# A fused state-space layer on 8 cores: products with C in a ring of their own, sums and norm steps at other places of the schedule

## The chip, the cores and the metric

The kernel runs on all 8 cores of one Trainium2 chip. Each core takes one sequence of the batch (4096 rows of 1024 numbers) and shares nothing with the others. The metric is the device time in microseconds of the slowest core; lower is better. A core has five engines that matter here: TensorE (PE, the matrix products), VectorE (DVE), ScalarE (ACT), GpSimd (POOL), and SyncE (SP), which issues all DMAs. Each works through its own list of instructions in order and waits on semaphores.

## The reference

```python
x = x + attn_a(layernorm(x))      # h = A*h + B_w x per position (128 states), y = C_w h + D*x
x = x + ffn(layernorm(x))         # 1024x1024, weights -1/0/+1 times a scale
x = x + attn_b(layernorm(x))      # the heavy part, below
x = x + ffn(layernorm(x))
# attn_b: xz = x @ W_in; depthwise conv over 4 positions, silu; dt, B, C from W_x and W_dt
# for each of 2048 channels and 16 states, along the sequence:
#   h = exp(dt*A)*h + (dt*x)*B ;  y = sum over the 16 states of h*C
# y = (y + x*D) * silu(z) ;  out = y @ W_out
```

## The kernel before

The sequence is cut into 8 chunks of 512 positions (`TC`). In a chunk the 2048 channels are 16 tiles of 128; two tiles make a pair, so there are 8 pairs (`NP`), and each pair has 16 states (`NST`). One pair and one state is a step: 8 x 8 x 16 = 1024 steps. A step `s = (c, p, n)` does this:

- `bC` (SP) brings C's row, broadcast to 128 partitions, into a ring of four tiles; every second step `bB` brings two rows of B.
- `e` (ACT, L877, twice): the decay exp(dt*A) of each tile, into `ps_dec`, a ring of three PSUM tiles.
- `u0` (DVE, L1066) and `u1` (POOL, L922), once in two steps: the products of dt*x with two rows of B, one instruction for each tile of the pair.
- `s` (DVE, L1075, twice): the scan of 512 positions, out of `ps_dec` and the product, into the pair `H(s)` of `s_ring`.
- `cc` (ACT, L882): saves the last column of both scans for the next chunk; not in the last chunk, which has none after it.
- `z` (POOL, L930): H(s) times C, one instruction of 128x1024, written in place over H(s). It waits for `bC`, for the second scan and for `cc`, because it destroys what `cc` reads.
- `zs` (PE, L749): adds both halves to `ps_y` with the identity as weights (four passes recorded for one step). It waits for `z`.

`H(s)` is `pair(s_ring, s % 6)`, six pairs. The scan of step s waits (L1073) for `zs` of step s-6.

After state 15 of a pair, `yg` (DVE, L1091, twice) multiplies `ps_y` by the gate; then `dx` (ACT, L869, twice) starts `ps_y` anew with the skip term x*D, and only then may `zs` of the next pair's state 0 run.

Beside the steps each chunk does other work for its neighbours: output product, norm, ffn and store of chunk c-1 (`oa`, `ob`, norm `D`, `fm`, `yo`), and for chunk c+1 three norms (`A`, `B`, `C`), the first scan layer, the ffn, then projection, convolution and `x_dbl` of all 16 tiles (`ix`, `cv`, `xd`). These pieces are placed in 256 slots a chunk, two slots a step. `Plan` keeps an estimated load per slot for PE, ACT and DVE (tables `PE_US`, `ACT_US`, `DVE_US`, a slot is 2.0) and puts a piece in the first slot where no engine gets later than `LIMIT`. A norm of two blocks of rows is `sq` (ACT, L771), `ve` (ACT, L776), `rs` (POOL, L911, the power -0.5), `nb` (ACT, L780, which waits for `rs`), `app` (ACT, L787), `tp` (PE, L664), `te` (ACT, L796); `place_norm` sets the slots.

`order` yields all stages in one list; each engine runs its own stages of that list in that order. So what stands ahead of an instruction on its engine is set by `order` and `place_chunk` alone.

## Time and profile before

| what | us |
|---|---|
| three runs: median (lowest to highest) | 4258.34 (4251.72 to 4434.76) |
| the profiled execution's own time | 4252.47 |
| its span, core 0, the slowest of 8 | 4250.9 |
| spans of the other cores | 4198.1 to 4236.2 |
| PE / DVE / ACT / POOL busy | 3427.5 / 3562.5 / 2529.6 / 3645.2 |

The span goes from the first to the last instruction of the slowest core. Busy is the union of an engine's instructions. The time of a chunk is read here as the time from its first product `z` to the next chunk's first; there are 300.0 us ahead of the first product and 67.4 us behind the last.

### The profile page before, as it was taken

To read this page: it belongs to the slowest core of one execution; us is meant where nothing else is said; L and a number is where in the kernel's file an instruction comes from. 1 tells how busy PE (TensorE), PEld (TensorE's weight loads), DVE (VectorE), ACT (ScalarE), POOL (GpSimd) and SP (SyncE) were. 2 spreads that over 40 slices of the span, in tenths; PEclk is the share of its full clock that TensorE was granted. 3 is DMA by queue.
4 is the path that set the end of the run, shared out by engine and by line. 5 is a ranking of instruction groups with operands and counts; after the bars stand their busy time and mean duration, and the time that the engine had idled before them with its cause. 6 is when DMAs were issued, how large, how long until landed. Compare 5 with 4: busy or idle time off the path is not lost.

```text
span 4250.9 us, 60228 instructions; the slowest of 8 cores (4198.1 to 4250.9 us)
## 1 busy us (share of the span) xinstructions
PE 3427.5 (81%) x11140; PEld 1439.2 (34%) x11140; DVE 3562.5 (84%) x3767; ACT 2529.6 (60%) x4899; POOL 3645.2 (86%) x1617
## 2 busy tenths in 40 slices
PE   1557887878988889888988789887898889886767
PEld 1223332333333333333333333333333333332223
DVE  5128898988999889888988889988899889999993
ACT  2337665567656765567655676567655776564552
POOL 0239999989999989988999889998999889999993
PEclk9779999999999999999999999998999899999999
DMA  3785877767667576865777687776866778778773
GB/s 104 243 264 165 215 186 176 188 183 201 187 180 214 165 202 180 184 195 168 205 177 193 170 195 190 179 207 160 213 184 189 195 171 209 184 195 188 161 178 103
DMA packets 328645, 791.48 MB, mean 186 GB/s; under 512 B 37011, under 2 KB 56723, under 8 KB 321299
## 3 DMA queue, kind: packets, MB, share of 16 engines
q1 hardware_dynamic: 328278, 787.63, 70.9%
q14 instruction: 264, 2.16, 0.2%
q8 instruction: 103, 1.69, 0.2%
HBM read 736.64 MB, written 50.86 MB: 185 GB/s over the span
## 4 chain that ended last, share of the span: by engine, by line
PE 39%; DVE 15%; issue 15%; DMA 12%; POOL 10%; ACT 7%; DVEq 1%; SPq 1%; ACTq 0%; POOLq 0%
PE ps_y L749 19%; DVE s_ring L1075 9%; DMA s_ring<-bcr 6%; POOL s_ring L930 5%; POOL s_ring L922 4%; ACT ps_dec L877 3%; DVE s_ring L1066 2%; PE ps_b L712 2%; PE ps_a L712 2%; PE ps_a L703 2%; PE ps_b L703 2%; PE ps_b L694 2%; PE ps_a L694 1%; DMA s_w<-wlin_t 1%; PE ps_a L741 1%
## 5 line engine op out<-in xcount | busy, mean ns | idle before, releaser
L930 POOL TENSOR_TENSOR s_ring<-s_ring 128x1024 f32<-128x1024 f32 x1024 | 2400.6, 2360 | 291.8 <-ACT s_Hcar L882 198.2
L749 PE MATMUL ps_y<-s_ring,s_ident 128*128 128x512 f32 x4096 | 2072.6, 639 | 327.5 <-POOL s_ring L930 269.3
L1075 DVE TENSOR_TENSOR_SCAN s_ring<-ps_dec,s_Hcar,s_ring 128x512 f32<-128x512 f32 x1792 | 2212.9, 1268 | 136.7 <-ACT ps_dec L877 88.3
L877 ACT ACTIVATE ps_dec<-s_dt,s_Aneg 128x512 f32<-128x512 f32 x2048 | 1393.7, 686 | 338.2 <-DVE s_ring L1075 335.4
L749 PEld LDWEIGHTS ps_y<-s_ring,s_ident 128*128 128x128 f32 x4096 | 794.2, 203 | 1245.9 <-issue 1192.4
L922 POOL TENSOR_TENSOR s_ring<-s_ring 128x1024 f32<-128x1024 f32 x512 | 1208.9, 2361 | 7.2 <-DMA s_ring<-bcr 7.2
L1066 DVE TENSOR_TENSOR s_ring<-ps_v,s_ring 128x1024 f32<-128x1024 f32 x512 | 613.4, 1198 | 6.8 <-DMA s_ring<-bcr 6.8
L882 ACT COPY s_Hcar<-s_ring 128x2 f32<-128x2 f32 x896 | 168.8, 188 | 401.1 <-DVE s_ring L1075 400.2
L1075 DVE TENSOR_TENSOR_SCAN s_ring<-ps_dec,s_ring 128x512 f32<-128x512 f32 x256 | 301.4, 1209 | 20.7 <-POOL s_ring L922 10.9
L1091 DVE SCALAR_TENSOR_TENSOR s_yg<-s_zg,ps_y 128x512 bf16<-128x512 f32 x128 | 82.0, 682 | 117.3 <-PE ps_y L749 117.1
L907 POOL CAST s_yg<-s_ring 128x4096 bf16<-128x4096 f32 x12 | 43.2, 3600 | 147.8 <-DMA s_ring<-Win 109.6
L664 PE MATMUL ps_a<-s_identb,s_xln 128*128 128x128 bf16 x512 | 51.0, 259 | 132.0 <-ACT s_xln L787 121.9
L741 PE MATMUL ps_a<-s_xm,s_winz 128*128 128x512 bf16 x504 | 125.6, 394 | 38.7 <-DMA s_winz<-win_t 29.2
L741 PE MATMUL ps_b<-s_xm,s_winz 128*128 128x512 bf16 x520 | 129.0, 393 | 27.5 <-DMA s_winz<-win_t 20.0
L712 PE MATMUL ps_b<-s_xm,s_winx 128*128 128x512 bf16 x504 | 126.8, 397 | 17.5 <-DMA s_winx<-win_t 11.8
L694 PE MATMUL ps_b<-s_w,s_xm 128*128 128x512 bf16 x520 | 126.3, 387 | 12.6 <-ACT s_xm L796 6.6
L703 PE MATMUL ps_a<-s_w,s_yg 128*128 128x512 bf16 x528 | 125.8, 384 | 11.0 <-DMA s_w<-wlin_t 11.0
L860 ACT COPY ps_dec<-s_dt 128x512 f32<-128x512 f32 x128 | 75.3, 588 | 98.5 <-DVE s_ring L1075 98.3
L712 PE MATMUL ps_a<-s_xm,s_winx 128*128 128x512 bf16 x520 | 126.8, 388 | 8.2 <-DMA s_winx<-win_t 5.7
L694 PE MATMUL ps_a<-s_w,s_xm 128*128 128x512 bf16 x504 | 121.8, 385 | 11.6 <-ACT s_xm L796 5.8
L1046 DVE SCALAR_TENSOR_TENSOR s_xc<-s_xc,ps_b 128x512 f32<-128x512 f32 x65 | 43.8, 673 | 103.3 <-ACT s_xc L834 103.1
L869 ACT ACTIVATE ps_y<-s_xc,s_Db 128x512 f32<-128x512 f32 x128 | 87.2, 681 | 70.7 <-DVE s_yg L1091 70.5
(154 smaller groups left out, 2896.1 us busy)
## 6 DMA issues: line engine op xcount, KB each, us to landing
s_ring<-bcr SPq DMA_DIRECT2D x512, 512.0 KB, 5.0
s_ring<-bcr SPq DMA_DIRECT2D x1024, 256.0 KB, 5.8
s_w<-wlin_t SPq DMA_DIRECT2D x48, 1024.0 KB, 8.1
s_winx<-win_t SPq DMA_DIRECT2D x128, 256.0 KB, 5.3
s_winz<-win_t SPq DMA_DIRECT2D x128, 256.0 KB, 6.2
s_x<-x SPq DMA_DIRECT2D x32, 512.0 KB, 4.6
s_ring<-Win SPq DMA_DIRECT2D x8, 2048.0 KB, 12.4
park<-s_x SPq DMA_DIRECT2D x32, 512.0 KB, 5.0
```

The source lines that it names most:

```text
L694: last = pe.matmul(ps[:, :], x_t(c)[:, TC * i + 128 * b:TC * i + 128 * (b + 1)], tile(s_w[h], i), start=(i == 0), stop=(i == KD - 1))
L703: last = pe.matmul(ps[:, :], YG(c, KD * e + i)[:, 128 * b:128 * (b + 1)], tile(s_w[e], i), start=(e == 0 and i == 0), stop=(e == 1 and i = ...
L712: last = pe.matmul(ps[:, :], s_wx[j % 2][:, 128 * i:128 * (i + 1)], tile(x_t(c), i), start=(i == 0), stop=(i == KD - 1))
L741: last = pe.matmul(ps[:, :], s_wz[jj][:, 128 * i:128 * (i + 1)], tile(x_t(c), i), start=(i == 0), stop=(i == KD - 1))
L749: last = pe.matmul(tile(ps_y, jj), s_ident[:, :], H(step_no(c, p, n))[:, jj, :], start=False, stop=(n == NST - 1), skip_group_check=True)
L869: act.activation(tile(ps_y, jj), XC(c, j), AF.Identity, scale=s_Db[:, j:j + 1]).then_inc(sem[k], 1)
L877: act.activation(DEC(*st), tile(s_dt[p % 2], jj), AF.Exp, scale=s_Aneg[:, a:a + 1]).then_inc(sem[k], 1)
L882: act.copy(s_Hcar[:, a:a + 2], H(step_no(c, p, n))[:, :, TC - 1]).then_inc(sem[k], 1)
L922: pool.tensor_tensor(UU(q, 1), both(V1), BB(q), ALU.mult).then_inc(sem[k], 1)
L930: pool.tensor_tensor(H(s), H(s), both(CB(s)), ALU.mult).then_inc(sem[k], 1)
L1066: v.tensor_mul(UU(q, 0), both(ps_v[:, :]), BB(q)).then_inc(sem[k], 1)
L1075: v.tensor_tensor_scan(H(s)[:, jj, :], DEC(*("e", c, p, n, jj)), U(s, jj), s_Hcar[:, a:a + 1] if c else 0.0, ALU.mult, ALU.add).then_inc(s ...
```

## The change

Products get pairs of their own: `H` becomes a ring of three pairs, and `Z`, three pairs, holds what `z` makes of them. All twelve tiles are those that the six pairs had. `z` no longer waits for `cc`; it waits for `zs` of step s-3. A scan waits for `z` of step s-3 and `cc` of step s-3, not for `zs` of step s-6. The products with B stay on the two rings of two pairs that they had.

In a step, `zs` now stands ahead of the slots' other work on PE, not behind it; `cc` stands behind the first `e` on ACT; `yg` stands half a step earlier; the first `dx` stands half a step earlier. `NORM_WAIT` puts `nb` at least five slots behind `ve`, where it was two. The planner's own loads follow these places.

```diff
+NORM_WAIT = 5
...
-            self.load["PE"][s] = {5: 0.0, 7: 3.9}.get(s % 32, 1.95 if s % 2 else 0.0)
+            self.load["PE"][s] = {4: 0.0, 6: 3.9}.get(s % 32, 0.0 if s % 2 else 1.95)
...
-            if s >= slot and late > LIMIT[name] and (name != "PE" or s % 2 == 0):
+            limit = 0.9 if name == "PE" and s % 32 == 3 else LIMIT[name]
+            if s >= slot and late > limit and (name != "PE" or s % 2):
...
             plan.put(s + 1, ("rs", c, w, b // 2))
+            s += NORM_WAIT
             for k in (b - 1, b):
-                t = max([s + 2] + [t + 1 for t in tp[:max(0, k - 1)]])
+                t = max([s] + [t + 1 for t in tp[:max(0, k - 1)]])
...
             yield ("bC",) + steps[i + 1]
+        if n == 3:
+            yield ("zs",) + steps[i - 3]
+        if n != 2 and i >= 2:
+            yield ("zs",) + steps[i - 2]
         if i:
             yield ("z",) + steps[i - 1]
...
         for jj in range(2):
-            if jj == 0 and i and steps[i - 1][0] + 1 < nch:
-                yield ("cc",) + steps[i - 1]
...
-            if (n, jj) in ((2, 1), (3, 0)):
-                yield ("dx", c, p, n - 2)
+            if n == 2:
+                yield ("dx", c, p, jj)
             yield ("s", c, p, n, jj)
             if jj == 0 and not even and q + 1 < len(batches):
                 yield ("u0",) + batches[q + 1]
+            if jj == 0 and i and steps[i - 1][0] + 1 < nch:
+                yield ("cc",) + steps[i - 1]
...
-            if jj == 0 and n == 2 and i > NST:
+            if jj == 1 and n == 1 and i > NST:
                 for k in range(2):
-                    yield ("yg",) + steps[i - 3][:2] + (k,)
+                    yield ("yg",) + steps[i - 2][:2] + (k,)
             yield from tl.get(slot + jj, ())
-            if jj == 1 and n == 3:
-                yield ("zs",) + steps[i - 3]
-            if jj == 1 and n != 2 and i >= 2:
-                yield ("zs",) + steps[i - 2]
...
-    H = lambda s: pair(s_ring, s % 6)
+    H = lambda s: pair(s_ring, s % 3)
+    Z = lambda s: pair(s_ring, 3 + s % 3)
...
-                        if c + 1 < NCH:
-                            pool.wait_ge(*after("cc", c, p, n))
-                        pool.tensor_tensor(H(s), H(s), both(CB(s)), ALU.mult).then_inc(sem[k], 1)
+                        if s >= 3:
+                            pool.wait_ge(*after("zs", *step(s - 3)))
+                        pool.tensor_tensor(Z(s), H(s), both(CB(s)), ALU.mult).then_inc(sem[k], 1)
...
-                        if s >= 6 and jj == 0:
-                            v.wait_ge(*after("zs", *step(s - 6)))
+                        if s >= 3 and jj == 0:
+                            v.wait_ge(*after("z", *step(s - 3)))
+                            if step(s - 3)[0] + 1 < NCH:
+                                v.wait_ge(*after("cc", *step(s - 3)))
```

PE, chunk 3, where its pair 3 ends and pair 4 begins. L749 is a step's sum (x2 is one step); the other lines are the neighbours' work. Before:

```order
L749 MATMUL ps_y<-s_ring,s_ident 128x512 x6
L664 MATMUL ps_b<-s_identb,s_xln 128x128 x8
L664 MATMUL ps_a<-s_identb,s_xln 128x128 x8
L749 MATMUL ps_y<-s_ring,s_ident 128x512 x2
L712 MATMUL ps_b<-s_xm,s_winx 128x512 x8
L749 MATMUL ps_y<-s_ring,s_ident 128x512 x2
L741 MATMUL ps_a<-s_xm,s_winz 128x512 x8
L721 MATMUL ps_b<-s_dlow,s_wdt 128x512
L723 MATMUL ps_b<-s_xbs,s_dg 128x512 x4
L749 MATMUL ps_y<-s_ring,s_ident 128x512 x4
```

The same place of the changed kernel, whose sums are L753:

```order
L753 MATMUL ps_y<-s_ring,s_ident 128x512 x2
L698 MATMUL ps_b<-s_w,s_xm 128x512 x8
L698 MATMUL ps_a<-s_w,s_xm 128x512 x8
L753 MATMUL ps_y<-s_ring,s_ident 128x512 x2
L698 MATMUL ps_b<-s_w,s_xm 128x512 x8
L753 MATMUL ps_y<-s_ring,s_ident 128x512 x2
L745 MATMUL ps_a<-s_xm,s_winz 128x512 x8
L753 MATMUL ps_y<-s_ring,s_ident 128x512 x4
```

In both pieces the two rows x2 ahead of the last are the sums of states 14 and 15, and the row x4 is states 0 and 1 of the next pair. The sums moved ahead of two slots' other work: the gate's product (L741, now L745) is followed at once by the row x4, where a convolution (L721, L723) stood between them. The neighbours' work runs later in the chunk now, so other pieces of it stand here.

DVE at the same place, before. L1075 is a scan, L1066 a product with B, L1091 the two `yg`:

```order
L1066 TENSOR_TENSOR s_ring<-ps_v,s_ring 128x1024
L1075 SCALAR_TENSOR_TENSOR s_ring<-ps_dec,s_Hcar,s_ring 128x512 x2
L1091 SCALAR_TENSOR_TENSOR s_yg<-s_zg,ps_y 128x512 x2
L1075 SCALAR_TENSOR_TENSOR s_ring<-ps_dec,s_Hcar,s_ring 128x512 x2
L1066 TENSOR_TENSOR s_ring<-ps_v,s_ring 128x1024
```

And now, with scans at L1081, products at L1070, `yg` at L1097, and the ffn's sums at L1037:

```order
L1070 TENSOR_TENSOR s_ring<-ps_v,s_ring 128x1024
L1081 SCALAR_TENSOR_TENSOR s_ring<-ps_dec,s_Hcar,s_ring 128x512
L1097 SCALAR_TENSOR_TENSOR s_yg<-s_zg,ps_y 128x512 x2
L1081 SCALAR_TENSOR_TENSOR s_ring<-ps_dec,s_Hcar,s_ring 128x512
L1037 SCALAR_TENSOR_TENSOR s_x,s_stC<-ps_a,s_thr,s_x 128x512
```

Two scans stood between the product with B and `yg`; one does now.

ACT a few steps ahead of that place, before, in norm `C` of chunk 4. L776 is `ve`, L780 `nb`, L882 `cc`, L877 `e`:

```order
L776 ACTIVATE s_stC<-s_stC,s_konst 128x2
L882 COPY s_Hcar<-s_ring 128x2
L877 ACTIVATE ps_dec<-s_dt,s_Aneg 128x512 x2
L780 ACTIVATE s_stC<-s_stC 128x1
L787 ACTIVATE s_xln<-s_x,s_stC 128x1024
L780 ACTIVATE s_stC<-s_stC 128x1
L882 COPY s_Hcar<-s_ring 128x2
L877 ACTIVATE ps_dec<-s_dt,s_Aneg 128x512
```

And in the changed kernel, a few slots later, for the first two blocks of the same norm (above it is its last two; `ve` is L780, `nb` L784, `cc` L886, `e` L881, `dx` L873, `zt` L894, `sq` L775):

```order
L780 ACTIVATE s_stC<-s_stC,s_konst 128x2
L881 ACTIVATE ps_dec<-s_dt,s_Aneg 128x512 x2
L873 ACTIVATE ps_y<-s_xc,s_Db 128x512
L886 COPY s_Hcar<-s_ring 128x2
L881 ACTIVATE ps_dec<-s_dt,s_Aneg 128x512
L873 ACTIVATE ps_y<-s_xc,s_Db 128x512
L881 ACTIVATE ps_dec<-s_dt,s_Aneg 128x512
L886 COPY s_Hcar<-s_ring 128x2
L894 ACTIVATE s_zg<-ps_a,s_konst 128x512
L775 ACTIVATE s_junk,s_stC<-s_x,s_stC 128x1024
L881 ACTIVATE ps_dec<-s_dt,s_Aneg 128x512
L784 ACTIVATE s_stC<-s_stC 128x1
```

Two decays stood between `ve` and `nb`; four stand there now, and `cc` comes behind its step's first decay.

## Rows read from the trace of the kernel before

**Rows 1.** The page's first line.
```profile
span 4250.9 us, 60228 instructions; the slowest of 8 cores (4198.1 to 4250.9 us)
```
**Rows 2.** Windows, chunks 0, 1, 2, 7: length, busy of each engine (instructions), clock, DMA.
```profile
300.04:774.29 474.25, 381.88 (x1170) 156.20 (x1171) 416.69 (x431) 303.74 (x609) 448.60 (x199) 0.93 0.71 185
774.29:1262.44 488.15, 421.51 (x1394) 179.85 (x1393) 438.46 (x458) 315.80 (x628) 450.48 (x202) 0.94 0.68 190
1262.44:1754.22 491.78, 421.42 (x1392) 178.36 (x1389) 439.53 (x458) 316.23 (x629) 450.37 (x201) 0.94 0.68 188
...
3730.24:4183.54 453.30, 333.61 (x874) 129.63 (x874) 407.52 (x388) 231.67 (x346) 440.46 (x193) 0.95 0.75 176
```
**Rows 3.** The source view of L930: durations, and what ended POOL's idle time before it.
```profile
L930 POOL TENSOR_TENSOR s_ring<-s_ring x1024: 2331/2356/2437, 300.0 to 4181.2; 128x1024 f32<-128x1024 f32 x171
...
  ACT s_Hcar L882: 198.2, 146
  DMA s_ring<-bcr: 72.8, 45
  DVE s_ring L1075: 18.4, 11
```
**Rows 4.** Waits of DVE within chunk 2: total us, times, longest.
```profile
DVE s_yg L1091 <- PE ps_y L749: 16.8, 7, 5.1
DVE s_ring L1075 <- ACT ps_dec L877: 10.1, 6, 3.3
DVE s_zg L1080 <- ACT s_zg L890: 7.7, 6, 2.6
```
**Rows 5.** Timeline of POOL in chunk 7: start, us, engine, line, [idle before].
```profile
4100.71 2.39 POOL L922 TENSOR_TENSOR s_ring<-s_ring 128x1024 f32<-128x1024 f32 x1
4103.01 4.70 POOL L930 TENSOR_TENSOR s_ring<-s_ring 128x1024 f32<-128x1024 f32 x2
4107.63 2.39 POOL L922 TENSOR_TENSOR s_ring<-s_ring 128x1024 f32<-128x1024 f32 x1
```
**Rows 6.** Timeline of all engines in chunk 3, around a pair's end.
```profile
2004.03 3.62 DVE L1075 TENSOR_TENSOR_SCAN s_ring<-ps_dec,s_Hcar,s_ring 128x512 f32<-128x512 f32 x3
...
2007.59 0.69 POOL L911 TENSOR_TENSOR s_stC<-s_stC,s_konst 128x2 f32<-128x2 f32 x1
...
2008.37 0.29 ACT L780 ACTIVATE s_stC<-s_stC 128x1 f32<-128x1 f32 x1 [3.01 <-POOL s_stC L911]
...
2010.15 0.18 ACT L882 COPY s_Hcar<-s_ring 128x2 f32<-128x2 f32 x1
...
2010.47 2.35 POOL L930 TENSOR_TENSOR s_ring<-s_ring 128x1024 f32<-128x1024 f32 x1 [2.19 <-ACT s_Hcar L882]
...
2011.15 1.28 DVE L1075 TENSOR_TENSOR_SCAN s_ring<-ps_dec,s_Hcar,s_ring 128x512 f32<-128x512 f32 x1 [3.51 <-ACT ps_dec L877]
...
2013.03 3.13 PE L749 MATMUL ps_y<-s_ring,s_ident 128*128 128x512 f32 x4
2013.47 2.45 DVE L1075 TENSOR_TENSOR_SCAN s_ring<-ps_dec,s_Hcar,s_ring 128x512 f32<-128x512 f32 x2
...
2017.72 1.88 PE L749 MATMUL ps_y<-s_ring,s_ident 128*128 128x512 f32 x4
...
2019.85 1.29 DVE L1091 SCALAR_TENSOR_TENSOR s_yg<-s_zg,ps_y 128x512 bf16<-128x512 f32 x2 [3.94 <-PE ps_y L749]
```
**Rows 7.** Waits of PE for products within chunk 2.
```profile
PE ps_y L749 <- POOL s_ring L930: 21.1, 17, 3.7
```
**Rows 8.** The same within chunk 7.
```profile
PE ps_y L749 <- POOL s_ring L930: 94.3, 63, 3.7
```
**Rows 9.** Timeline of POOL in the stretch ahead of the first step.
```profile
158.78 0.69 POOL L911 TENSOR_TENSOR s_stC<-s_stC,s_konst 128x2 f32<-128x2 f32 x1
...
166.19 0.69 POOL L911 TENSOR_TENSOR s_stC<-s_stC,s_konst 128x2 f32<-128x2 f32 x1 [6.72 <-ACT s_stC L776]
169.21 3.60 POOL L907 CAST s_yg<-s_ring 128x4096 bf16<-128x4096 f32 x1 [2.34 <-DMA s_ring<-Win]
```

More of the change, by code:

```diff
@@ L44, in __init__ @@
         for s in range(slots if scan else 0):
-            self.load["PE"][s] = {5: 0.0, 7: 3.9}.get(s % 32, 1.95 if s % 2 else 0.0)
-            self.load["ACT"][s] = (0.92 if s % 2 == 0 else 0.72) + {5: 0.7, 6: 0.7, 26: 0.6, 27: 0.6}.get(s % 32, 0.0)
-            self.load["DVE"][s] = 1.27 + (1.26 if s % 4 == 2 else 0.0) + {4: 1.35, 27: 0.65, 28: 0.65}.get(s % 32, 0.0)
+            self.load["PE"][s] = {4: 0.0, 6: 3.9}.get(s % 32, 0.0 if s % 2 else 1.95)
+            self.load["ACT"][s] = (0.92 if s % 2 == 0 else 0.72) + {4: 0.7, 5: 0.7, 26: 0.6, 27: 0.6}.get(s % 32, 0.0)
+            self.load["DVE"][s] = 1.27 + (1.26 if s % 4 == 2 else 0.0) + {3: 1.35, 27: 0.65, 28: 0.65}.get(s % 32, 0.0)
     def put(self, slot, *stages):
@@ L748, in _ @@
                         for jj in range(2):
-                            last = pe.matmul(tile(ps_y, jj), s_ident[:, :], H(step_no(c, p, n))[:, jj, :], start=False, stop=(n == NST - 1), skip_group_check=True)
+                            last = pe.matmul(tile(ps_y, jj), s_ident[:, :], Z(step_no(c, p, n))[:, jj, :], start=False, stop=(n == NST - 1), skip_group_check=True)
                         last.then_inc(sem[k], 1)
```

## The prediction

> **What bounds the kernel now.** I read the time per chunk first. The first products of chunks 1 and 7 start at 774.29 and 3730.24 us, so the six chunks 1 to 6 take 2956 us, 492.7 each; chunk 0 takes 474.3 and chunk 7 takes 453.3 [rows 2]. The 300.0 us ahead and 67.4 behind make up the span of 4250.9 [rows 1, 2].
>
> In chunks 1 and 2 POOL is busy for 450.4 us, DVE for 439, PE for 421, ACT for 316 [rows 2]. So POOL idles 42 us in an average chunk and DVE 54. Neither is full, both are near it, and the rest is what they wait for. POOL has no other work than products (192 large ones a chunk), so the floor of a chunk is some 450 us as long as POOL does them.
>
> Next, POOL's waits. Ahead of the product with C it idles 198.2 us over 146 waits until ACT's `cc`, 72.8 us until C's row has landed, and 18.4 us until a scan [rows 3]. Chunk 7 has no `cc`; there POOL's products stand back to back, 4103.01 - 4100.71 = 2.30 us apart, 6.92 for two steps [rows 5], and the chunk takes 453.3 us for 440.5 us of POOL. It has also less work beside the steps (DVE 407.5, PE 333.6) [rows 2], so it is a bound and not a forecast for the others.
>
> Third, how a `cc` wait arises. In chunk 3 ACT has `nb` in its queue, which needs POOL's `rs`; ACT stands 3.01 us, `cc` comes behind it at 2010.15, and the product starts at 2010.47 after POOL has idled 2.19 us. The scans that it needs had ended by 2007.65 (2004.03 + 3.62). The same stop of ACT keeps the next decay from DVE, which idles 3.51 us [rows 6]. Then `yg` waits 3.94 us for PE: the product of state 15 was ready at 2012.82 (2010.47 + 2.35), PE started its sum at 2017.72, with state 14's sum and a slot's work in between, and ended it at 2019.60 [rows 6]. Chunk 2's sums of these DVE waits are 16.8 us for `yg`, 10.1 for decays, 7.7 for the gate's tanh [rows 4].
>
> **The change part by part.** *Product without `cc`.* What goes is 198.2 us of POOL waiting, in chunks 0 to 6. What is late next is the scan itself. At the least a wait still saves the copy and its way, 0.2 to 0.3 us, 146 x 0.25 = 37 us in all; at the most all 198. In rows 6 the full 2.19 us go, since the scan had ended 2.8 us earlier. The instance is nearer to the upper end, but it is a long wait, and short ones hold mostly the scan. I take three quarters, 150 us, if DVE can follow.
>
> *Can DVE follow?* With 150 us less a chunk would take 471 us, and DVE would have 32 us of idle time in it in place of 54. So some 20 us of DVE's waits must go as well. `yg`: its sum now stands two slots' work earlier on PE. In rows 6 it could start at 2012.9 and end near 2014.9 in place of 2019.6, and the scan ahead of the new place of `yg` ends at 2015.92 - 1.2 = 2014.7. I take about 1 us of wait a pair in place of 2.1 (16.8 / 8), 8 us a chunk saved; bounds 0 and 16.8. Decays: `nb` stands three slots later, some 5 us at 492.7 / 256 = 1.92 us a slot, more than the 3.01 us of rows 6; I take 7 of chunk 2's 10.1 us [rows 4], bounds 0 and 10.1. `cc` behind the first decay brings each decay about 0.3 us forward, 2 us more a chunk. The earlier `yg` brings `dx` and the gate forward, 1 or 2 us. Together 19 us. POOL's side and DVE's side so meet at about 470: POOL 450.4 + 18 (C's row 9, scans 9), DVE 439 + 31. I take 469.
>
> *Scan waits for the product three steps before.* Two scans ahead, DVE can't go. At the even step the product with B on POOL, which it needs anyway, stands behind that product. At the odd step the product in question is POOL's next, 2.31 us after it [rows 5], while the even step's two scans take 2.4 (3.62 / 3 each) [rows 6]. Cost 0, since POOL then has two products in hand. If it did hold DVE by 0.15 us at each of 448 odd steps, it would be 67 us at most.
>
> *Product waits for the sum three steps before.* Between the end of product s-3 and the start of s lie at least three products, 6.9 us [rows 5], for a sum of 1.9 us. The cover fails where PE stands: in rows 6 state 14's sum ends at 16.16 (2013.03 + 3.13), while its product ended near 2007.6; state 1 of the next pair could then start 1 us late. That stop of PE waits for the norm, which is now asked for later, so I take 1 us a chunk, inside the 18; the bound is 5 us a chunk.
>
> *PE.* It does the same work, 421 us of 469. The same number of sums stands in the same cyclic order, but each now gates the slots' work one product later.
>
> *Ends.* Ahead of the first step both `rs` of norm `C` of chunk 0 now stand behind POOL's fourth cast, which ends at 172.8; the later one was at 166.19 [rows 9], so that norm may end 6.6 us later. Casts and loads of weights still run until the first step and hide part of it; I take +4, bounds -8 and +12. The tail gets its first ffn product ahead of the last two transposes: -1. Chunk 7 has no `cc`: 0. Chunk 0 idles 25.7 us on POOL: -13, about half.
>
> *Sum.* 6 x (469 - 492.7) = -142; -13; +4 - 1; together -152. The profiled execution took 4252.5, 1.6 above its span. The calmer two of the three runs are 4251.7 and 4258.3, so I set 4252.5 - 152 = 4100 as the time, 3.7% below.
>
> **A rule against it.** The product takes 2331 to 2437 ns over all 1024 [rows 3], with DVE busy for 89% of chunk 2 and 90% of chunk 7 [rows 2]. The Trainium skill ("GPSIMD: programming the Q7 cores", Limitations) says that GpSimd shares an SBUF port with VectorE, with contention possible; the more closely the two run side by side, the more that would cost. "SBUF — State Buffer" (Who interferes with whom) narrows it to VectorE instructions with two SBUF inputs or in a 2-port mode. By the first page alone the gain would shrink, by the second it wouldn't, as scans and products with B take one input from PSUM. The spread of 4% in the row goes with the second. The floor of 450 stays.
>
> **The rivals.** (1) *POOL fills up:* the DVE waits vanish with ACT's, and every chunk looks like chunk 7. Then 450.4 + 5 = 455 a chunk: 6 x -37.7 - 20 = -246, 4007 us. For it: chunk 7's back-to-back products. Against it: DVE would have 16 us of idle time left, and the gate and the C rows alone take that.
>
> (2) *DVE keeps its waits:* POOL meets the scans where it met `cc`. DVE 439 + 43 = 482 a chunk: 6 x -10.7 - 8 = -72, 4180 us. For it: decays and gate wait for ACT and PE, which the ring doesn't touch. Against it: rows 6, where they have one cause with `cc`.
>
> (3) *PE becomes the bound, slower:* PE now waits for the newest product before each slot's work, and ACT and DVE get transposes, projections and gates late. In chunk 2 PE waits 21.1 us for products [rows 7], in chunk 7, with little else to do, 94.3 [rows 8]. Chunk 2 is 421.4 busy and 70.4 idle, so 49 us are other waits. With w for products a chunk is 421 + 49 + w if nothing else shrinks: slower from w = 22 on, over 2% slower from w = 35. At w = 40, 6 x 18 + 10 = +118, 4370 us. Against it: the wait comes in exchange for waits behind it, and the planner's load knows the new place.
>
> (4) *The table doesn't do what it says:* the norms, stretched by three slots each, end so late that the next chunk's first decays wait. Chunk 7's limits don't hold that, and I see the last of that work still ahead of its use; about 4250.
>
> **How the numbers follow.** Chances: forecast 0.56, (1) 0.13, (2) 0.20, (3) 0.07, (4) 0.04. A measurement can tell about 2%, 85 us: faster is below 4173. The forecast and (1) lie there, 0.69, with a small part of (2), which straddles the line: 0.05 of its 0.20. Within 2% are the rest of (2), most of (4) and the mildest part of (3). So 0.72, 0.20, 0.08. The range takes (1) nearly whole and (2) to beyond its middle: 4010 to 4215. The forecast's own range is 4050 to 4160.
>
> **What would show it.** Right: no wait of POOL for ACT's copy; POOL busy for 95 to 97% of chunks 1 to 6; waits of the product for the scan 5 to 12 us a chunk, for C's row 8 to 15; `yg` waiting 1 us a pair; ACT's wait for `rs` near nothing. Wrong in size: scans take the whole place of `cc` at POOL (2). Wrong in kind: PE's waits for products above 35 us a chunk (3), products that wait for PE at L753 or scans that wait for products at L934 by more than 5 us a chunk, a span of the first 300 us that grows by over 12, or products over 2.44 us.

## The result, and the profile after

The changed kernel takes 4305.24 us, in the profiled execution and as the median of all five; the three that are compared lie between 4291.65 and 4305.24. The ratio to the kernel before is 1.0098, with a 95% interval of 1.0079 to 1.0117: slower by 1%. The forecast was 4100 us, in a range of 4010 to 4215. It was wrong in size and in sign. Executions in which one half of the chip ran slow are left out of every comparison here, and where only one execution was left no ratio is given.

The wait for ACT's copy is gone, as forecast. The time went up all the same. Here are the page's first line, its part 1 and part 4, and the row of the products:

```profile
span 4303.7 us, 61252 instructions; the slowest of 8 cores (4235.8 to 4303.7 us)
PE 3430.8 (80%) x11140; PEld 1421.7 (33%) x11140; DVE 3577.8 (83%) x3767; ACT 2526.9 (59%) x4899; POOL 3646.4 (85%) x1617
PE 31%; DMA 21%; POOL 15%; issue 13%; DVE 11%; ACT 5%; SPq 2%; DVEq 1%; ACTq 0%; POOLq 0%
L934 POOL TENSOR_TENSOR s_ring<-s_ring 128x1024 f32<-128x1024 f32 x1024 | 2406.6, 2369 | 341.1 <-DMA s_ring<-bcr 229.4
```

The engines do the same work as before, to 16 us. In the chain that ended last, DMA now holds 21%; in the kernel before that line reads:

```profile
PE 39%; DVE 15%; issue 15%; DMA 12%; POOL 10%; ACT 7%; DVEq 1%; SPq 1%; ACTq 0%; POOLq 0%
```

The windows by chunk, which answer to [rows 2] (chunks 0, 2 and 7; chunk 1 begins at 799.10):

```profile
303.29:799.10 495.81, 388.80 (x1168) 155.99 (x1168) 417.48 (x430) 303.13 (x608) 448.94 (x200) 0.92 0.80 177
1298.40:1802.40 504.00, 422.13 (x1396) 176.65 (x1396) 441.21 (x457) 315.31 (x628) 450.38 (x201) 0.95 0.73 185
...
3785.50:4238.40 452.90, 337.77 (x874) 130.51 (x874) 409.73 (x388) 230.03 (x346) 440.75 (x193) 0.94 0.75 176
```

Chunks 1 to 6 take (3785.50 - 799.10) / 6 = 497.7 us each, where they took 492.7. Chunk 0 is 21.6 us longer, chunk 7 as long as before (0.4 us shorter). The stretch ahead is 3.3 us longer and the tail 2.1 shorter. Together that is 30.4 + 21.6 - 0.4 + 3.3 - 2.1 = 52.8 us, the difference of the spans. POOL's 450.4 us a chunk did not move, so the time is in POOL's waits. The source view of the products, which answers to [rows 3]:

```profile
L934 POOL TENSOR_TENSOR s_ring<-s_ring x1024: 2331/2360/2501, 303.3 to 4236.0; 128x1024 f32<-128x1024 f32 x171
...
  DMA s_ring<-bcr: 229.4, 109
  DVE s_ring L1081: 63.4, 53
  PE ps_y L753: 45.8, 27
```

Read the three rows against [rows 3]. ACT's 198.2 us are gone. C's row went from 72.8 to 229.4, scans from 18.4 to 63.4, and 45.8 for the new wait for a sum came in. The sum went from 289.4 to 338.6: up by 49, beside 53 of span. In chunk 2 alone C's row costs 47.2 of the 504 us, where it cost 4.6 before:

```profile
POOL s_ring L934 <- DMA s_ring<-bcr: 47.2, 19, 6.5
```

So the question is why the rows of C come late, when the change touches none of their instructions. The timeline of chunk 2 shows one case. The rows of POOL, then SP's issues, then PE's, of one stretch:

```profile
1617.60 2.35 POOL L934 TENSOR_TENSOR s_ring<-s_ring 128x1024 f32<-128x1024 f32 x1 [2.02 <-DMA s_ring<-bcr]
...
1629.13 2.36 POOL L934 TENSOR_TENSOR s_ring<-s_ring 128x1024 f32<-128x1024 f32 x1
1637.99 2.35 POOL L934 TENSOR_TENSOR s_ring<-s_ring 128x1024 f32<-128x1024 f32 x1 [6.50 <-DMA s_ring<-bcr]
```
```profile
1615.65 0.32 SPq L609 DMA_DIRECT2D s_ring<-bcr  x1
1627.64 0.32 SPq L570 DMA_DIRECT2D s_winx<-win_t  x1
1628.11 0.32 SPq L603 DMA_DIRECT2D s_ring<-bcr  x1
1628.52 0.38 SPq L609 DMA_DIRECT2D s_ring<-bcr  x1
```
```profile
1618.14 3.57 PE L745 MATMUL ps_b<-s_xm,s_winz 128*128 128x512 bf16 x8 [3.55 <-DMA s_winz<-win_t]
1621.51 4.33 PE L753 MATMUL ps_y<-s_ring,s_ident 128*128 128x512 f32 x8
1625.67 1.89 PE L716 MATMUL ps_a<-s_xm,s_winx 128*128 128x512 bf16 x8
```

L609 issues a row of C, L603 two rows of B, L570 a tile of the projection's weights `wx`, which must wait until the projection `ix` (L716) two tiles back has read the buffer. The product at 1637.99 uses the row issued at 1628.52. That row's buffer was free at 1619.95, when the product four steps back ended (1617.60 + 2.35). SP could not issue it, because ahead of it in its list stood the load at L570, and that waited for L716. L716 stood behind 4.33 us of sums, and these behind the gate's product (L745), ahead of which PE had itself stood 3.55 us for a load of weights; it ended at 1627.56. SP issued L570 at 1627.64, then B's 512 KB, then C's row, 8.6 us after its buffer was free. It then took over 9 us to land behind B's transfer, and POOL stood 6.50 us. (The 2.02 us at 1617.60 have the same form: that product's row was issued at 1607.09, 7.7 us after its buffer was free.)

SP computes nothing, and the page gives it no busy time, so only its own waits show this. Waits of SP by line, before:

```profile
SPq L597 <- DVE s_ring L1066: 999.7, 384, 6.7
...
SPq L565 <- PE ps_b L712: 138.8, 48, 16.7
SPq L565 <- PE ps_a L712: 123.9, 53, 8.5
```

and after:

```profile
SPq L601 <- DVE s_ring L1070: 1124.8, 343, 7.9
...
SPq L569 <- PE ps_b L716: 218.7, 54, 12.4
SPq L569 <- PE ps_a L716: 213.3, 56, 12.3
```

At the weights' load SP stands 432 us in place of 263. While it stands there, or at B's buffer (L601), no row of C is issued, whether its buffer is free or not.

Counted over all rows of C in the trace, 221 of 1020 are issued over 4 us after their buffer came free, 119 before, and ahead of their products stand 189 of POOL's 229 us (47 of 73 before). Sorted by where SP stood longest meanwhile, POOL's waits for C's rows are 80.2 us behind the load of `wx` (7.8 before), 47.7 behind loads of the layers' weights (L556; 10.7 before), and 43.4 behind loads of x, which wait for a store of y (L533; 21.3 before). So the load of `wx` is the largest of these holds and not the only one.

The medians from issue to landing on the page, before and after, first B's rows and then C's:

```profile
s_ring<-bcr SPq DMA_DIRECT2D x512, 512.0 KB, 5.0
s_ring<-bcr SPq DMA_DIRECT2D x1024, 256.0 KB, 5.8
```
```profile
s_ring<-bcr SPq DMA_DIRECT2D x512, 512.0 KB, 5.8
s_ring<-bcr SPq DMA_DIRECT2D x1024, 256.0 KB, 6.9
```

C's row, half as long as B's transfer, lands later, and got 1.1 us slower. The 6.9 us are the median of all rows. In the trace the 541 rows issued within 1 us of B's transfer have a median of 7.35 us, the others 6.39.

### The profile page after: what moved, and what is told of

Read it like the earlier page. It is cut to its first block, busy times and chain, and to the rows that moved or that the text cites. A ratio compares the mean times of both kernels' runs of the same rounds, so it can differ in the third digit from the quotient of the medians.

```text
span 4303.7 us, 61252 instructions; the slowest of 8 cores (4235.8 to 4303.7 us)
## 1 busy us (share of the span) xinstructions
PE 3430.8 (80%) x11140; PEld 1421.7 (33%) x11140; DVE 3577.8 (83%) x3767; ACT 2526.9 (59%) x4899; POOL 3646.4 (85%) x1617
## 4 chain that ended last, share of the span: by engine, by line
PE 31%; DMA 21%; POOL 15%; issue 13%; DVE 11%; ACT 5%; SPq 2%; DVEq 1%; ACTq 0%; POOLq 0%
PE ps_y L753 15%; DMA s_ring<-bcr 12%; POOL s_ring L934 11%; DVE s_ring L1081 6%; POOL s_ring L926 4%; DMA s_winz<-win_t 3%; ACT ps_dec L881 2%; DVE s_ring L1070 2%; DMA y<-s_x 2%; PE ps_a L745 2%; PE ps_a L707 2%; PE ps_b L716 2%; PE ps_b L745 1%; PE ps_b L707 1%; PE ps_a L716 1%
## 5 line engine op out<-in xcount | busy, mean ns | idle before, releaser
L934 POOL TENSOR_TENSOR s_ring<-s_ring 128x1024 f32<-128x1024 f32 x1024 | 2406.6, 2369 | 341.1 <-DMA s_ring<-bcr 229.4
L753 PE MATMUL ps_y<-s_ring,s_ident 128*128 128x512 f32 x4096 | 2064.0, 634 | 503.5 <-POOL s_ring L934 487.7
L1081 DVE TENSOR_TENSOR_SCAN s_ring<-ps_dec,s_Hcar,s_ring 128x512 f32<-128x512 f32 x1792 | 2224.4, 1269 | 115.3 <-POOL s_ring L934 61.2
L881 ACT ACTIVATE ps_dec<-s_dt,s_Aneg 128x512 f32<-128x512 f32 x2048 | 1391.7, 685 | 652.1 <-DVE s_ring L1081 649.6
L753 PEld LDWEIGHTS ps_y<-s_ring,s_ident 128*128 128x128 f32 x4096 | 774.4, 200 | 1431.9 <-issue 1385.1
L926 POOL TENSOR_TENSOR s_ring<-s_ring 128x1024 f32<-128x1024 f32 x512 | 1214.3, 2372 | 16.8 <-DMA s_ring<-bcr 16.8
L1070 DVE TENSOR_TENSOR s_ring<-ps_v,s_ring 128x1024 f32<-128x1024 f32 x512 | 612.8, 1197 | 1.7 <-DMA s_ring<-bcr 1.5
L1081 DVE TENSOR_TENSOR_SCAN s_ring<-ps_dec,s_ring 128x512 f32<-128x512 f32 x256 | 302.8, 1209 | 32.4 <-POOL s_ring L934 14.1
L745 PE MATMUL ps_a<-s_xm,s_winz 128*128 128x512 bf16 x504 | 145.5, 441 | 82.6 <-DMA s_winz<-win_t 48.7
L745 PE MATMUL ps_b<-s_xm,s_winz 128*128 128x512 bf16 x520 | 143.6, 426 | 79.6 <-DMA s_winz<-win_t 39.8
L886 ACT COPY s_Hcar<-s_ring 128x2 f32<-128x2 f32 x896 | 159.1, 178 | 0.0
L1097 DVE SCALAR_TENSOR_TENSOR s_yg<-s_zg,ps_y 128x512 bf16<-128x512 f32 x128 | 81.8, 681 | 81.6 <-PE ps_y L753 81.3
L716 PE MATMUL ps_b<-s_xm,s_winx 128*128 128x512 bf16 x512 | 130.9, 402 | 14.2 <-DMA s_winx<-win_t 11.9
L716 PE MATMUL ps_a<-s_xm,s_winx 128*128 128x512 bf16 x512 | 125.6, 389 | 7.9 <-DMA s_winx<-win_t 7.8
L873 ACT ACTIVATE ps_y<-s_xc,s_Db 128x512 f32<-128x512 f32 x128 | 87.1, 681 | 71.1 <-DVE s_yg L1097 70.8
L864 ACT COPY ps_dec<-s_dt 128x512 f32<-128x512 f32 x128 | 75.3, 588 | 78.6 <-DVE s_ring L1081 78.0
L707 PE MATMUL ps_b<-s_w,s_yg 128*128 128x512 bf16 x480 | 112.6, 379 | 5.9 <-DMA s_w<-wlin_t 4.2
```

Source lines behind the costliest of these rows:

```text
L707: last = pe.matmul(ps[:, :], YG(c, KD * e + i)[:, 128 * b:128 * (b + 1)], tile(s_w[e], i), start=(e == 0 and i == 0), stop=(e == 1 and i = ...
L716: last = pe.matmul(ps[:, :], s_wx[j % 2][:, 128 * i:128 * (i + 1)], tile(x_t(c), i), start=(i == 0), stop=(i == KD - 1))
L745: last = pe.matmul(ps[:, :], s_wz[jj][:, 128 * i:128 * (i + 1)], tile(x_t(c), i), start=(i == 0), stop=(i == KD - 1))
L753: last = pe.matmul(tile(ps_y, jj), s_ident[:, :], Z(step_no(c, p, n))[:, jj, :], start=False, stop=(n == NST - 1), skip_group_check=True)
L873: act.activation(tile(ps_y, jj), XC(c, j), AF.Identity, scale=s_Db[:, j:j + 1]).then_inc(sem[k], 1)
L881: act.activation(DEC(*st), tile(s_dt[p % 2], jj), AF.Exp, scale=s_Aneg[:, a:a + 1]).then_inc(sem[k], 1)
```

## The experiments

The theory after the result (T): the ring does its work, but the new order holds SP in front of C's rows, and the rows behind B's transfer are too late to fill POOL's new freedom. The rivals: the ring's own waits (for sums and scans) took the gain; the sums ahead of PE's work made PE the bound; the longer norm distance costs. Twelve kernels ran. The 246 us for C's rows in the expectations are all of POOL's waits for broadcast rows, 229.4 for C's and 16.8 for B's.

### 1. The ring alone, the order alone

The first has only the ring split, on the order before:

```diff
-    H = lambda s: pair(s_ring, s % 6)
+    H = lambda s: pair(s_ring, s % 3)
+    Z = lambda s: pair(s_ring, 3 + s % 3)
...
-                        if c + 1 < NCH:
-                            pool.wait_ge(*after("cc", c, p, n))
-                        pool.tensor_tensor(H(s), H(s), both(CB(s)), ALU.mult).then_inc(sem[k], 1)
+                        if s >= 3:
+                            pool.wait_ge(*after("zs", *step(s - 3)))
+                        pool.tensor_tensor(Z(s), H(s), both(CB(s)), ALU.mult).then_inc(sem[k], 1)
...
```

> The kernel before, with only the rings changed: products into Z, the scan waits for product and copy of step s-3, the product waits for the sum of step s-3; order of all stages, planner and norm as before. Theory T (C's rows are late because the new order of PE's work holds and bunches SyncE's issues): the ring alone keeps its gain, 4150 to 4210 us, POOL waits for C's row 80 to 130 us, mean landing of C's rows near 6.2 us. Rival R (the new waits between scan, product and sum of step s-3 cost what the copy's wait gave): 4250 to 4320 us, with POOL's waits for PE's sums above 10 us a chunk.

Ratio 1.0004, interval 0.9972 to 1.0035: nothing. The theory's 4150 to 4210 us failed; the rival's range holds, with 126.6 / 8 = 15.8 us a chunk for sums. The source view of its products:

```profile
  PE ps_y L750: 126.6, 68
  DMA s_ring<-bcr: 115.7, 67
  DVE s_ring L1078: 51.8, 57
```

294 us of waits in place of 289. The 198 us of ACT were exchanged for the sums (126.6), more C rows (+43) and more scans (+33). With `zs` behind the slots' work, three product pairs do not always cover it. So late rows of C are not the new order's doing alone: the ring by itself lets them count for more.

The second is the changed kernel with these hunks undone: the new order on the old ring.

> The changed kernel with the old ring: six pairs, product in place and waiting for the copy. Order, planner's loads and the norm's distance as changed. Theory T: the order is what costs: 4300 to 4360 us, POOL waits for C's row about 150 to 250 us and for the copy 50 to 120 us. Rival R: the order is harmless or helps, 4180 to 4250 us, with waits for C's row near the 80 us of before.

Ratio 1.0233, interval 1.0103 to 1.0363. The order alone, sums, copy, norm distance and planner's loads together, makes the kernel slower.

ACT's copy costs POOL 228.8 us, where 50 to 120 had been expected. And C's rows are late without the ring too (156.2 where the kernel before has 72.8), and SP stands 418 us at the weights' load. On this order the ratio goes from 1.0233 to 1.0098 with the ring, but the two intervals overlap.

### 2. The sums back behind the slots' work

The changed kernel with `zs`, `yg`, `dx` and the planner's load for them at their old places:

```diff
...
-        if n == 3:
-            yield ("zs",) + steps[i - 3]
-        if n != 2 and i >= 2:
-            yield ("zs",) + steps[i - 2]
...
-            if jj == 1 and n == 1 and i > NST:
+            if jj == 0 and n == 2 and i > NST:
                 for k in range(2):
-                    yield ("yg",) + steps[i - 2][:2] + (k,)
+                    yield ("yg",) + steps[i - 3][:2] + (k,)
             yield from tl.get(slot + jj, ())
+            if jj == 1 and n == 3:
+                yield ("zs",) + steps[i - 3]
+            if jj == 1 and n != 2 and i >= 2:
+                yield ("zs",) + steps[i - 2]
```

> The changed kernel with the sums on PE, the gate's product and the skip term back at their old places, and the planner's PE load as before; new ring, copy behind the first decay and the longer distance in the norm stay. Theory T in its narrow form (it is the sums ahead of PE's other work): waits for C's row fall from 246 to about 100 us, 4170 to 4230 us. If the norm's distance is what bunches SyncE's issues, or the ring is what costs: 4280 to 4330 us, waits for C's row stay above 200 us.

Ratio 0.9839, interval 0.9777 to 0.99: 2.6% below the changed kernel. C's rows are back near where they were before, and SP's wait at the weights' load falls from 432 to 202 us:

```profile
  PE ps_y L752: 89.5, 51
  DMA s_ring<-bcr: 82.6, 59
  DVE s_ring L1080: 39.5, 28
```
```profile
SPq L568 <- PE ps_a L715: 117.8, 46, 9.2
...
SPq L568 <- PE ps_b L715: 84.2, 43, 12.4
```

The sums' place, with the loads that the planner keeps for it, makes the rows late. As expected of late sums, the products wait longer for them, 89.5 in place of 45.8, and even so this is the better trade.

### 3. C's row issued ahead of B's rows

The changed kernel, with two of SP's issues in the other order; no other engine's list changes:

```diff
+        if i + 1 < len(steps):
+            yield ("bC",) + steps[i + 1]
         if even:
...
                 yield ("bB",) + batches[q + 2]
-        if i + 1 < len(steps):
-            yield ("bC",) + steps[i + 1]
```

> The changed kernel with one edit: at even steps SyncE issues C's row ahead of the two rows of B. Theory T (POOL is held by late rows of C, which at even steps stand behind a wait for VectorE's product with B): the rows of odd steps are issued 1 to 2.5 us sooner, POOL's waits for C's row fall from 246 to 80 to 150 us, and the time falls to 4200 to 4250 us. Rival (the late row only stands where another wait would: scan or sum): waits for C's row fall but those for scans and sums rise by as much, 4290 to 4310 us.

Ratio 0.9735, interval 0.9685 to 0.9786: 3.6% below the changed kernel, by exchanging two issues, and more than expected. At even steps the row now waits neither for the buffer of B's rows nor behind B's 512 KB. The median of all rows falls from 6.9 to 4.9 us, while B's transfer goes from 5.8 to 5.9. The exchange does both at once, earlier issue and quicker landing, and no run tells them apart:

```profile
  DMA s_ring<-bcr: 72.6, 42
  DVE s_ring L1081: 51.8, 58
  PE ps_y L753: 50.3, 30
```
```profile
s_ring<-bcr SPq DMA_DIRECT2D x512, 512.0 KB, 5.9
s_ring<-bcr SPq DMA_DIRECT2D x1024, 256.0 KB, 4.9
```

SP's own waits show the exchange: it now stands mostly where it should, until POOL frees the buffer of C's row (L608, 380.1 us until now), and less at B's (L601), where it stood 1124.8 us.

```profile
SPq L608 <- POOL s_ring L934: 1126.2, 639, 5.0
SPq L601 <- DVE s_ring L1070: 466.5, 275, 5.1
```

It still stands 398 us at the weights' load. The landing agrees with the Trainium skill ("DMA: Bandwidth & Descriptors", Queues, rings and completion order): on each DMA engine the descriptors of an issuing engine's ring are taken in ring order. Here the small transfer that is issued second pays for the large one.

The same edit on three other kernels:

> The kernel before with the one edit of the run before: at even steps C's row is issued ahead of the two rows of B; product in place and waiting for the copy as it was. Theory T (C's rows are what the changed kernel trades the copy's wait for, and the edit pays there only): before waits 36 to 73 us for C's rows, so 4200 to 4240 us at best, the copy's wait stays near 200 us. Rival (late rows of C hold both kernels alike, and the ring is worth nothing by itself): 4140 to 4170 us, as much below before as the changed kernel with the edit.

On the kernel before: a single time, 4221.19 us, beside 4244.33, 4251.27 and 4266.42 of the kernel before on the same chip: 0.5 to 1.1% less, without an interval. C's rows cost 26.0 us there, ACT's copy still 208.4.

> Sums, gate product and skip term at their old places and C's row first, new ring, copy behind the first decay, longer distance in the norm. If the two cures remove the same late rows: 4130 to 4180 us, no better than C's row first alone. If they are separate (rows of C; PE's neighbours' work late and SyncE held for it): 4080 to 4130 us.

On the kernel with late sums: 0.9766 (0.9734 to 0.9798), against 0.9839 without the edit and 0.9735 with early sums. The two cures do not add. Rows of C cost 23.0 us here in place of the 72.6 with early sums, but sums 115.7 in place of 50.3: POOL's waits come to 174.4 us beside 174.7. Late sums make the rows earlier and the sums later, and with C's row first the two cancel.

> The kernel before with the new rings and C's row first, all else as before. Theory T: ring alone gave nothing (ratio 1.000) because 116 us of C's rows, 127 us of sums and 56 us of scans took the copy's place; with C's rows early 60 to 90 us come back, 4160 to 4200 us, the wait for sums of step s-3 stays above 100 us. Rival (the sums' wait is what limits the ring with the old order): 4230 to 4260 us.

On the ring alone: 0.9885 (0.9844 to 0.9926). Rows cost 35.6, sums 104.4, scans 83.8.

And on the new order with the old ring:

> The old ring (product in place, waiting for the copy) with the changed order and C's row first. It gives the ring's own worth once C's rows are early, beside the run of the changed kernel with C's row first (ratio 0.9735). Theory: the ring is worth 2 to 3% there, so 4230 to 4280 us, copy's wait 200 to 230 us. Rival (the ring is worth nothing, C's row first does it all): 4140 to 4170 us.

0.9948 (0.9914 to 0.9981), where the order alone had 1.0233. ACT's copy costs 203.9 us and rows 34.1.

With the changed kernel, the ring alone and the order alone these make a table of the three choices (ratio to before; 0.992 is from one run, beside the mean of the three above):

| | rows behind B's | rows ahead of B's |
|---|---|---|
| old ring, old order | 1 | 0.992 |
| new ring, old order | 1.0004 | 0.9885 |
| old ring, new order | 1.0233 | 0.9948 |
| new ring, new order | 1.0098 | 0.9735 |

In the last column the ring alone brings 0.3% and the order alone nothing, beside a single run, while both bring 1.9%. With C's rows early the ring is worth 2.1% on the new order and the order 1.5% on the new ring, both clear of the intervals: the two parts of the change need each other and the early rows. In the first column the order costs 2.3% without the ring and 0.9% with it. Issue order on SP is worth about 1% under the old order of the engines, and 2.8% and 3.6% under the new one.

### 4. The norm distance

`NORM_WAIT` set back to 2 in the changed kernel:

```diff
-NORM_WAIT = 5
+NORM_WAIT = 2
```

> The changed kernel with the norm's old distance of two slots. If the longer distance is worth its 5 us stops of ScalarE: slower than the changed kernel, 4330 to 4400 us, with VectorE's waits for decays back at 80 to 100 us. If the longer distance is what presses the neighbours' work together and holds SyncE: 4200 to 4260 us, waits for C's row under 150 us.

1.0071 (1.0022 to 1.0119), against 1.0098: no difference beyond the intervals, and the times (4278.97 to 4290.62 us) lie in neither of the expected ranges. In the changed kernel POOL is held by C's rows, which could hide such a gain, so the same edit went on the best kernel (below) as well:

> The changed kernel with C's row first, the weights' load two slots later, and the norm's old distance of two slots. In the uncured kernel the distance was worth nothing (ratios 1.0071 and 1.0098). If late rows of C hid its worth: VectorE's waits for decays and for the copy rise from 46 to about 110 us and the time from 4106 to 4130 to 4170 us. If the distance is worth nothing here either: 4095 to 4120 us.

0.9673 (0.9624 to 0.9722) against 0.9681 (0.9605 to 0.9757): none there either. The distance does what it says to ACT: with the short one ACT waits 85.6 us for `rs` in this kernel, with the long one 23.2, in two waits. (In the kernel before it waits 144.5, the sum of 55.4, 37.8, 31.8 and 19.5 for the four norms' tiles; in the changed kernel 21.7.)

With the short distance DVE waits 38.1 us for decays and 55.2 for the copy; with the long one, 26.3 and 20.2. POOL's waits hardly change, 146.8 and 140.9: with the new ring the product does not wait for ACT, and DVE's 47 us more cost POOL little. With the old ring the distance was not tried by itself.

### 5. The weights' load later

If SP is held at the `wx` load, the load can be placed two slots later, nearer to when its buffer is free:

```diff
-        plan.put(ix[-2] + 1, ("wx", c, j))
+        plan.put(ix[-2] + (3 if c else 1), ("wx", c, j))
```

> The changed kernel with one edit: SyncE's load of the projection's weights, which waits for the product of two tiles before, stands two slots (3.8 us) later in the list, in chunks 1 to 7. C's row stays behind the rows of B. If SyncE, held at that load for PE (432 us in the changed kernel, 263 before), is what makes C's rows late: its wait there falls to 100 to 200 us, POOL's waits for C's rows from 246 to 120 to 180 us, 4200 to 4260 us. Rival (the load's hold is harmless; the rows are late for the wait on the product with B and the transfer of B alone): waits for C's rows stay above 210 us, 4280 to 4310 us.

0.996 (0.9924 to 0.9997), 1.4% below the changed kernel. SP stands 142 us at that load in place of 432, and C's rows cost POOL 155.5 in place of 229.4:

```profile
SPq L569 <- PE ps_a L716: 71.5, 35, 9.3
SPq L569 <- PE ps_b L716: 70.6, 32, 11.6
```
```profile
  DMA s_ring<-bcr: 155.5, 95
```

The 74 us are near the 80.2 that stood behind this load. Late sums left more of its hold, 202 us, and yet took C's rows to 82.6: they shortened the other holds of SP as well (POOL's waits behind loads of the layers' weights are 8.5 us there, and 38.6 here).

With both edits, C's row ahead of B's and the load later:

> Both edits on the changed kernel: C's row first and the weights' load two slots later. If the two cure the same late rows: 4130 to 4160 us, as with C's row first alone. If the hold still costs with C's row first (80 us of waits for C's rows were left): 4090 to 4130 us.

0.9681 (0.9605 to 0.9757); its runs lie between 4105.7 and 4128.2 us. With its short-distance form above this is the fastest kernel of the study, 3.2% below before and 4.1% below the changed one. The two edits do not add in full, 3.6% and 1.4% against 4.1%. Beside C's row first alone the later load brings 0.5%, with intervals that overlap; C's rows fall from 72.6 to 48.3 us. Its products and its chunk 2:

```profile
  DMA s_ring<-bcr: 48.3, 30
  DVE s_ring L1081: 46.7, 52
  PE ps_y L753: 45.9, 25
```
```profile
1241.58:1709.93 468.35, 410.80 (x1392) 173.97 (x1392) 439.23 (x457) 317.18 (x629) 449.88 (x201) 0.97 0.77 199
```

The chunk is the 469 us of the forecast. In chunk 2 the products wait 10.3 us for scans, 4.2 for sums and 3.8 for rows, 18 us in all; the forecast had allowed 18.

### POOL's waits account for every time

The sum of POOL's waits ahead of its products with C, by the source view of each kernel's slowest core, beside its span:

| kernel | rows | copy | sums | scans | all | span | span less waits |
|---|---|---|---|---|---|---|---|
| before | 72.8 | 198.2 | - | 18.4 | 289.4 | 4250.9 | 3961.5 |
| changed | 229.4 | 0 | 45.8 | 63.4 | 338.6 | 4303.7 | 3965.1 |
| ring only | 115.7 | 0 | 126.6 | 51.8 | 294.1 | 4262.4 | 3968.3 |
| order only | 156.2 | 228.8 | - | 14.8 | 399.8 | 4368.1 | 3968.3 |
| sums late | 82.6 | 0 | 89.5 | 39.5 | 211.6 | 4178.2 | 3966.6 |
| C's row first | 72.6 | 0 | 50.3 | 51.8 | 174.7 | 4144.8 | 3970.1 |
| weights later | 155.5 | 0 | 27.5 | 90.0 | 273.0 | 4237.0 | 3964.0 |
| both | 48.3 | 0 | 45.9 | 46.7 | 140.9 | 4105.1 | 3964.2 |

The last column stays within 9 us while the spans differ by 263. In the other six kernels it lies between 3968.3 and 3978.7. An engine's work and idle time always make up the span, so the sum by itself is an account and not a cause; what it shows is that all the time that changes stands ahead of these products. The kernel's time is POOL's work, the ends, and what POOL waits for ahead of its products; in these kernels nothing that left that sum alone was worth anything.

## Why the prediction was wrong, point by point

**What bounds the kernel: right.** POOL's busy time stayed at 450.4 us a chunk, and the last table shows every time following POOL's waits.

**The wait for the copy goes: right.** 198.2 us became 0. It was credited with 150, a quarter being left for scans that come late. The scans took 63.4 - 18.4 = 45 us back, so 153 are left, and their own "9" a chunk came out at 63.4 / 8 = 7.9. The rows of C (+156.6) and the new wait for sums (+45.8) took all of it and more.

**"POOL 450.4 + 18 (C's row 9, scans 9)": this term failed.** C's row was put in at what it cost before, 72.8 / 8, as if the rows came at fixed times. They cost 229.4 / 8 = 29 us a chunk, and 47.2 in chunk 2 in place of 4.6. The price of a DMA's wait was carried over from [rows 3] without asking what stands ahead of its issue. Two causes are shown. One is that the sums ahead of PE's other work make SP stand longer ahead of C's rows; late sums gain 2.6%. The hold at the load of `wx`, 263 to 432 us, is the largest part: a later load takes it to 142 and gains 1.4%. The other is the issue behind B's rows, whose exchange gains 3.6%. With both mended C's rows cost 48.3 / 8 = 6.0 us a chunk (3.8 in chunk 2), and the kernel takes 4105.69 to 4128.23 us, near the forecast of 4100; but that is another kernel than the one forecast, and meets the number by edits that the forecast did not have. That the row's slack would shrink as POOL stops standing at the copy should have been seen as well: the ring alone, on the old order, raises the rows' cost from 72.8 to 115.7.

**What the prediction asked of moved instructions and did not do.** It worked out what the sums' new place does for `yg`, and noted that the slots' work on PE comes later; it did not follow who waits for that work. `ix` is waited for by SP's `wx` load, and behind that load stand C's rows. That chain has four links (PE, SP, DMA, POOL), and its parts were in the trace of before: the 263 us at L565 among SP's waits, and the rows of C issued behind it. What they would cost was harder to see there, as only 7.8 us of POOL's waits stood behind that load.

**The product waits for the sum, "1 us a chunk", bound 5: too small.** It is 45.8 / 8 = 5.7, and 5.7 in the cured kernel as well, just above the bound. The prediction named the place where the cover of three products fails, where PE stands, and put it too low.

**The scan waits for the product, "cost 0", bound 67: too small.** DVE stood 75.3 us in 85 waits; with the rows in time, 31.9. Most of it followed from late products. Not priced at all was the scan's wait for the copy three steps before, 20.2 us in the cured kernel. What these waits of DVE cost in time no run tells apart; POOL's waits for scans, 7.9 us a chunk in the changed kernel, stayed below the forecast 9.

**Decays: right in chunk 2; `yg`: half of what was expected.** Waits of DVE in chunk 2, answering to [rows 4]:

```profile
DVE s_yg L1097 <- PE ps_y L753: 13.0, 5, 4.2
DVE s_ring L1081 <- POOL s_ring L934: 11.3, 11, 3.4
DVE s_zg L1086 <- ACT s_zg L894: 9.5, 8, 1.6
...
DVE s_ring L1081 <- ACT ps_dec L881: 1.7, 3, 0.9
```

Decays fell from 10.1 to 1.7 (7 of them had been taken as gained), `yg` from 16.8 to 13.0, where some 8.8 had been expected; in the cured kernel's chunk 2 it is 4.4. The experiments on the norm distance show that with the new ring the decays' share does not reach the time.

**Ends: right; chunk 0: not.** +3.3 ahead (+4 had been taken) and -2.1 behind (-1). Chunk 0 came out at +21.6 in place of -13; in the cured kernel it takes 471.9, -2.4.

**The rule against it.** In the changed kernel the product has a median of 2360 ns and a longest of 2501, against 2356 and 2437; the mean went from 2360 to 2369. The longest is above the 2.44 us that the prediction had named as a sign. With DVE busy for 94% of chunk 2 (439.23 of 468.35), the cured kernel has a median of 2358. The Trainium skill ("GPSIMD: programming the Q7 cores", Limitations) speaks of possible contention at a port shared with VectorE. A growth of it with VectorE's share does not show in these medians, and in the mean it is 0.4% at most; what both kernels have of it alike cannot be seen so.

**The rivals.** The one for the slower side, PE as the bound, named its sign: over 35 us of PE's waits for products in chunk 2. The sign appeared, 57.9 in place of 21.1 [rows 7] (chunk 7: 96.4, where it was 94.3 [rows 8]), and its reading was wrong.

```profile
PE ps_y L753 <- POOL s_ring L934: 57.9, 40, 6.0
```

PE waits for products because POOL waits for rows. By the rival's own sum a chunk would take 421 + 49 + 57.9 = 528 us; chunk 2 took 504, as PE's other waits fell from 49 to 24 (504.00 - 422.13 - 57.9). The kernel with C's row first leaves PE's list as it is and takes 3.6% off, and the cured one waits 38.2 us for products in its chunk 2, above the named 35, at 468 us a chunk. One thing of it came true: PE does its neighbours' work later, and someone is held by that. The rival named ACT and DVE; it was SP. The three other rivals did not come: POOL never filled up; scans took 45 us more of POOL's time and not the copy's 198; and the norms' distance was worth nothing either way. Two signs of "wrong in kind" came as well: products waited 5.7 us a chunk for sums and scans 11.3 us in chunk 2 for products, where over 5 had been named. POOL was busy for 450.4 of 497.7 us, some 90%, where 95 to 97 had been named for a right forecast. None of the five cases had C's rows as the bound, though [rows 3] put them second among POOL's waits.

**The chances.** They do not follow from their own terms: 0.69 and 0.05 make 0.74 for faster, not 0.72, and slower got 0.08, more than the 0.07 of the only rival that is slower.

**What stays open.** Why B's rows land in 5.8 us and not in 5.0, and why the DMA engines' share in chunk 2 rose from 0.68 to 0.73 while they moved the same bytes in more time, was not tried. In the cured kernel the share is 0.77 at a higher rate, with C's rows at 48.3 us. Of SP's other holds, at the loads of the layers' weights and of x, none was moved by itself. How much of the 3.6% is the earlier issue and how much the quicker landing is open too.

## What to carry to other kernels

Before a wait is priced at what it cost before, go down the list of the engine that issues what is waited for: each wait ahead of the issue, SP's too, is part of the price, and a change that makes its releaser later can make the transfer late, though it touches neither. Put the small transfer that a full engine waits for ahead of the large one that has two steps of time, and ask for weights when their buffer is free, not when the plan first allows. And where one engine carries the time, add up its waits of all kinds, before and after: a wait removed is worth what the sum falls by, and here other kinds took all of it.

## What the runs showed of the hardware

In the changed kernel a broadcast row of 256 KB lands in 7.35 us (median of 541) when the same engine issued a transfer of 512 KB within 1 us ahead of it, in 6.39 (483) otherwise. With the row issued ahead of the large transfer the median of all 1024 is 4.9 in place of 6.9; the large one goes from 5.8 to 5.9 only.

A wait of one DMA on SP stops every later issue, also of rows whose buffers are free: 8.6 us in the case shown. SP stood 432 us over the kernel at one line. The Trainium skill ("DMA: Bandwidth & Descriptors", Anatomy of one DMA — SWDGE (gpsimd) path) says that the semaphore wait of a DMA happens on the issuing sequencer, ahead of its dispatch; the timeline agrees, as L570 goes out 0.08 us after L716 ends and the issues behind it follow only then.

POOL's product of 128x1024 numbers takes the same time in place (2356 ns, median) and into another tile (2360).
